# Opening the feed-forward inside the attention's last batch, in one block instead of two

## The edit

There is one block. Each engine's attention program calls `opening` at given slots of its last batch and of the pass behind it (slot numbers from 32 on are that pass). In these calls batch 0 of the feed-forward is opened: x1 loaded before group 3's stacks, statistics at slot 21, normalisation at 25, the four turned tiles at 27 to 30 (ScalarE their upper halves, VectorE the lower), the routing at 31 and 32, the upper halves of Wo and of w1 from 33 on, and the lower ones at 36, 41, 46 and 48. Tensors of the feed-forward are placed anew, so that those written early lie where the attention has been read, and waits on the attention's semaphores (`ends`) guard what is reused. The w2 split, the bases and everything else of the feed-forward follow when the attention's program is over. In batch 0, VectorE takes the statistics of batch 1 ahead of the hidden tiles and normalises it after the first instead of the fourth.

```diff
+        def sync(sp, opening):
...
                 for g in range(1, NG) if cur else ():
+                    if not nxt and g == NG - 1:
+                        opening(0)
                     for j in range(G):
                         stack_head(i, g, j)
                 for j in range(G) if nxt else ():
                     stack_head(i + 1, 0, j)
+                if cur and not nxt:
+                    opening(1)
 
             iterations(sp, body)
-            for t in range(TT):
-                sp.wait_ge(x1_stored[t], 16 * NB)
-
-        @block.gpsimd
-        def _(pool):
+
+        def gpsimd(pool, opening):
...
+                elif cur:
+                    opening()
...
+                    if not nxt:
+                        opening(slot if cur else 2 * H + slot)
...
+        ends = {"values": (av_full, NB * NG), "products": (qk_full, n_qk(NB - 1, NG - 1, 1)), "v": (v_full, NB * TT),
+                "reads": (wo_evac, NB * TT), "wo": (wo_full, NB * TT), "last k": (qk_evac, n_qk(NB - 1, NG - 1, 1)),
+                "wo before": (wo_evac, (NB - 1) * TT)}
+        stacks_read = [(stacked[j], 16 * 2 * BLK * NB * NG) for j in range(G)]
+        Attention.programs = sync, gpsimd, tensor, scalar, vector
+        Attention.sems, Attention.ends, Attention.stacks_read, Attention.x1_stored, Attention.lin = sems, ends, stacks_read, x1_stored, lin
...
-            load_x1(0, 0)
-            sp.dma_start(wo_raw, Wo.rearrange("(p t) n -> p t n", t=DT)).then_inc(wo_in, 16)
+            if opening == 0:
+                for t in range(TT):
+                    sp.wait_ge(x1_stored[t], 16)
+                sp.wait_ge(*ends["v"])
+                load_x1(0, 0)
+                return
+            if opening == 1:
+                sp.wait_ge(*ends["products"])
+                sp.dma_start(wo_raw, Wo.rearrange("(p t) n -> p t n", t=DT)).then_inc(wo_in, 16)
+                return
             load_expert(0, 0, first=True)
+            for t in range(TT):
+                sp.wait_ge(x1_stored[t], 16 * NB)
             iterations(body)(sp)
...
+            def rstds(n):
                 pool.wait_ge(mv_done, n_tok(n, TT - 1))
                 nc.gpsimd.tensor_tensor(vare[:], mv[:, :, 1], eps_c[:], ALU.add).then_inc(vare_done, 1)
                 pool.wait_ge(vare_done, n + 1)
                 nc.gpsimd.tensor_tensor(rstd[:], vare[:], mhalf[:], ALU.pow).then_inc(rstd_done, 1)
-                if isinstance(n, int) and n == 0:
+
+            def prepare(n, par):
+
+                if not (isinstance(n, int) and n == 0):
+                    rstds(n)
+                else:
                     pool.wait_ge(bo_ready, 1)
+                    pool.wait_ge(w2_split, CHUNKS - DT)
...
+            if opening:
+                pool.wait_ge(*ends["products"])
+                identity(nc, pool, ident, ident_ready)
+                nc.gpsimd.memset(eps_c[:], EPS).then_inc(pool_consts, 1)
+                nc.gpsimd.memset(mhalf[:], -0.5).then_inc(pool_consts, 1)
+                pool.wait_ge(pool_consts, 2)
+                pool.dma_start(wp1[:], Wp1.rearrange("(t p) n -> p t n", p=P)).then_inc(consts_in, 16)
+                pool.dma_start(wp2[:], Wp2).then_inc(consts_in, 16)
+                pool.dma_start(bp1_c[:], bp1.rearrange("(p a) -> p a", a=1)).then_inc(consts_in, 16)
+                pool.dma_start(bp2_r[:], bp2.rearrange("(a n) -> a n", a=1)).then_inc(consts_in, 16)
+                pool.dma_start(bo_row[:], bo.partition_broadcast(P)).then_inc(consts_in, 16)
+                pool.dma_start(gate[:, 0:1], g_ffn.partition_broadcast(P)).then_inc(consts_in, 16)
+                rstds(0)
+                return
...
+                            if t == 0 and j == BANKS - 2:
+                                pe.wait_ge(*ends["reads"])
...
-            pe.wait_ge(ident_ready, 2)
-            pe.wait_ge(consts_in, 16 * 6)
-            for t in TURNED:
-                turn(0, t)
-            route_hidden(0)
-            route_logits(0)
-            pe.wait_ge(wo_split, 1)
+            if opening is not None:
+
+                if opening == 27:
+                    pe.wait_ge(ident_ready, 2)
+                    pe.wait_ge(*ends["wo before"])
+                    pe.wait_ge(*ends["last k"])
+                if 27 <= opening <= 30:
+                    if opening > 28:
+                        pe.wait_ge(xt_evac, opening - 28)
+                    turn(0, TURNED[opening - 27], free[0 if opening % 2 else 2])
+                if opening == 31:
+                    pe.wait_ge(consts_in, 16 * 6)
+                    pe.wait_ge(xt_evac, TT)
+                    route_hidden(0)
+                if opening == 32:
+                    route_logits(0)
+                if opening == 36:
+                    pe.wait_ge(logit_done, 1)
+                return
             iterations(body)(pe)
...
-            for t in TURNED:
-                turned(0, t)
-            route_hidden(0)
-            route_exp(0)
-            act.wait_ge(wo_in, 16)
-            nc.scalar.activation(wo[0][:], wo_raw, ACT.Copy).then_inc(wo_hi, 1)
-            for c in range(CHUNKS):
+            if opening is not None:
+                if opening == 27:
+                    for read in stacks_read:
+                        act.wait_ge(*read)
+                    act.wait_ge(*ends["last k"])
+                if 27 <= opening <= 30:
+                    turned(0, TURNED[opening - 27], free[0 if opening % 2 else 2])
+                if opening == 31:
+                    act.wait_ge(consts_in, 16 * 6)
+                    route_hidden(0)
+                    nc.scalar.activation(gate[:, 1:2], gate[:, 0:1], ACT.Tanh).then_inc(gate_ready, 1)
+                if opening == 32:
+                    route_exp(0)
+                if opening == 33:
+                    act.wait_ge(wo_in, 16)
+                    nc.scalar.activation(wo[0][:], wo_raw, ACT.Copy).then_inc(wo_hi, 1)
+                    for c in range(DT):
+                        weights(0, c)
+                return
+            act.wait_ge(*ends["values"])
+            for c in range(DT, CHUNKS):
                 weights(0, c)
+            act.wait_ge(*ends["reads"])
+            for t in range(TT):
+                act.wait_ge(x1_stored[t], 16 * NB)
             iterations(body)(act)
...
+                first = isinstance(b, int) and b == 0
+                if first:
+                    statistics(1, 1)
                 for j in range(FT):
                     hidden(b, j)
-                    if nxt and j == 0:
+                    if nxt and j == 0 and not first:
                         statistics(b + 1, 1 - par)
-                    if nxt and j == 3:
+                    if nxt and j == (0 if first else 3):
                         normalise(b + 1, 1 - par)
...
-            statistics(0, 0)
-            normalise(0, 0)
-            for t in TURNED:
-                turned(0, t)
-            route_logits(0)
-            route_choice(0)
+            if opening is not None:
+                if opening == 21:
+                    dve.wait_ge(*ends["products"])
+                    statistics(0, 0)
+                if opening == 25:
+                    normalise(0, 0)
+                if opening == 27:
+                    for read in stacks_read:
+                        dve.wait_ge(*read)
+                    dve.wait_ge(*ends["last k"])
+                if 27 <= opening <= 30:
+                    turned(0, TURNED[opening - 27], free[0 if opening % 2 else 2])
+                if opening == 32:
+                    route_logits(0)
+                    route_choice(0)
+                if opening == 36:
+                    dve.wait_ge(wo_hi, 1)
+                    nc.vector.tensor_tensor(wo[1][:], wo_raw, wo[0][:].bitcast(F32), ALU.subtract).then_inc(wo_split, 1)
+                    weights(0, 0)
+                if opening in (41, 46, 48):
+                    weights(0, 1 + (41, 46, 48).index(opening))
+                return
             dve.wait_ge(gate_ready, 1)
             nc.vector.tensor_scalar(gate[:, 2:3], gate[:, 1:2], SHARE, None, ALU.mult).then_inc(share_ready, 1)
             dve.wait_ge(share_ready, 1)
             nc.vector.tensor_scalar(bo_row[:], bo_row[:], gate[:, 2:3], None, ALU.mult).then_inc(bo_ready, 1)
-            dve.wait_ge(wo_hi, 1)
-            nc.vector.tensor_tensor(wo[1][:], wo_raw, wo[0][:].bitcast(F32), ALU.subtract).then_inc(wo_split, 1)
             bases(0, 0)
-            for c in range(CHUNKS):
+            dve.wait_ge(*ends["values"])
+            for c in range(DT, CHUNKS):
                 weights(0, c)
             iterations(body)(dve)
...
+        attention = Attention.programs
+        with sems, nc.Block() as block:
+            @block.sync
+            def _(sp):
+                attention[0](sp, lambda step: sync(sp, step))
+                sync(sp)
...
+            @block.vector
+            def _(dve):
```

(119 more changed lines are left out.)

## The program it belongs to

```
# x, ctx: (16, 512, 512) fp32; 16 heads of 32; NAV 128; 8 experts; hidden width 1024
x = x + tanh(g_xattn) * cross_attention(layernorm(x), ctx, ctx, mask)   # q, k, v, softmax, values, Wo
n = layernorm(x)
probs = softmax(gelu(n[:, -1, :] @ Wp1 + bp1) @ Wp2 + bp2)
sel = argmax(probs)                                      # one expert for each batch
h = gelu(n @ W1[sel] + b1[sel])
out = (h @ W2[sel] + b2[sel]) @ Wo + bo
x = x + tanh(g_ffn) * (n + 0.3 * out)
```

## The kernel as it stood

| | before |
|---|---|
| median of 3 runs | 2858.23 us (2851.9 to 2860.03) |
| profiled execution, its own time | 2866.24 us |
| span of the profile | 2864.7 us |
| TensorE (PE) busy | 2718.9 us, 95% |
| ScalarE (ACT) busy | 2013.9 us, 70% |
| VectorE (DVE) busy | 1780.6 us, 62% |
| GpSimd (POOL) busy | 373.8 us, 13% |

### Profiler output for the unedited kernel

The page is one execution under the profiler, slowest core; times in us unless marked ns, Lnnn a source line. Parts: engine busy times, 40 slices in busy tenths (PEclk is TensorE's granted clock), DMA queues, the critical chain, the costliest instruction groups (busy, mean ns, idle before and its releaser), DMA issues. The chain is left out here.

```text
span 2864.7 us, 51001 instructions
## 1 busy us (share of the span) xinstructions
PE 2718.9 (95%) x15264; PEld 2119.0 (74%) x15264; DVE 1780.6 (62%) x3832; ACT 2013.9 (70%) x3481; POOL 373.8 (13%) x487
## 2 busy tenths in 40 slices
PE   6899999999999999999999999958999999999999
PEld 5676776777767777777677776637888888888887
DVE  5566656666566565665666656547666766676664
ACT  5777878777778787877777777736555655565553
POOL 1011111111111111111111111111110011001110
PEclk9999999999999999999999999979999999999999
DMA  5233323333333233332433333323323332333231
GB/s 157 68 89 104 104 73 104 91 99 93 82 106 98 82 93 98 92 103 66 115 84 96 92 88 95 86 77 126 107 89 137 108 107 88 134 108 110 88 130 47
DMA packets 139064, 280.13 MB, mean 98 GB/s; under 512 B 37248, under 2 KB 37248, under 8 KB 138816
## 3 DMA queue, kind: packets, MB, share of 16 engines
q1 hardware_dynamic: 116688, 206.78, 24.0%
q0 software_dynamic: 22256, 72.12, 8.5%
HBM read 144.55 MB, written 33.55 MB: 62 GB/s over the span
## 5 line engine op out<-in xcount | busy, mean ns | idle before, releaser
L532 DVE CUSTOM_DVE_ANT_0 a_prob<-a_psS,a_maskb 128x512 f32<-128x512 f32 x1024 | 666.5, 689 | 684.1 <-PE a_psS L344 654.3
L465 ACT ACTIVATE a_prob<-a_prob,a_nbias 128x512 f32<-128x512 f32 x1024 | 732.0, 717 | 111.0 <-DVE a_nbias L532 96.3
L474 ACT ACTIVATE a_pT<-a_psT 128x1024 f32<-128x1024 f32 x512 | 523.4, 1022 | 113.8 <-PE a_psT L352 109.8
L352 PE MATMUL a_psT<-a_ident,a_prob 128*128 128x128 f32 x4096 | 543.1, 276 | 55.3 <-ACT a_pT L474 53.7
L352 PEld LDWEIGHTS a_psT<-a_ident,a_prob 128*128 128x128 f32 x4096 | 472.2, 142 | 135.1 <-ACT a_pT L474 72.5
L344 PE MATMUL a_psS<-a_k_stack,a_q_stack 96*128 96x512 f32 x1024 | 373.5, 443 | 20.9 <-DMA a_k_stack<-a_k_st_lo 13.0
L363 PE MATMUL a_psC<-a_pT,a_v 128*32 128x512 f32 x2048 | 234.8, 599 | 7.1 <-ACT a_pT L474 7.1
L862 PE MATMUL f_lin<-f_xnT_hi,f_w_hi 128*128 128x512 f32 x512 | 200.0, 391 | 13.3 <-DVE f_w_lo L1072 13.3
L862 PE MATMUL f_lin<-f_hT_hi,f_w_hi 128*128 128x512 f32 x512 | 204.7, 400 | 0.0
L862 PE MATMUL f_lin<-f_hT_hi,f_w_lo 128*128 128x512 f32 x512 | 200.0, 391 | 0.0
L862 PE MATMUL f_lin<-f_xnT_lo,f_w_hi 128*128 128x512 f32 x512 | 199.8, 390 | 0.0
(11 more groups left out here) (147 smaller groups left out, 4643.4 us busy)
## 6 DMA issues: line engine op xcount, KB each, us to landing
f_raw<-in_L_ffn_W SPq DMA_DIRECT2D x128, 512.0 KB, 5.7
a_q_stack<-a_q_st_hi SPq DMA_DIRECT2D x512, 64.0 KB, 2.0
a_k_stack<-a_k_st_hi SPq DMA_DIRECT2D x512, 64.0 KB, 2.0
a_tile<-in_x POOLq DMA_DIRECT2D x96, 256.0 KB, 4.2
a_tile<-in_ctx POOLq DMA_DIRECT2D x64, 256.0 KB, 2.9
a_q_stack<-a_q_st_lo SPq DMA_DIRECT2D x256, 64.0 KB, 2.0
a_k_stack<-a_k_st_lo SPq DMA_DIRECT2D x256, 64.0 KB, 2.0
f_base<-x SPq DMA_DIRECT2D x16, 1024.0 KB, 5.6
```

The source lines that it names most:

```text
L352: mm = nc.tensor.transpose(psT[:, qt % 2, kt * P:(kt + 1) * P], prob[:, qt, kt * P:(kt + 1) * P], ident[:])
L465: nc.scalar.activation(prob[:, qt], prob[:, qt], ACT.Exp, bias=nbias[:, h % 2, qt:qt + 1], scale=-1.0, accum_out=rsum[:, qt, h:h + 1]).the ...
L474: nc.scalar.activation(out, psT[:].rearrange("p q (k c) -> p q k c", k=TT), ACT.Copy).then_inc(t_evac, 1)
L532: nc.vector.tensor_tensor_reduce(prob[:, qt], psS[:, qt % 2], maskb[:, qt], -SCALE, 3e38, ALU.add, ALU.min, nbias[:, h % 2, qt:qt + 1]).th ...
```

## On the chip

Faster: a run takes 0.82% less time than it did.

The changed kernel takes 2834.95 us (median of 5 runs, 2827.57 to 2841.11) against 2858.61 us before (5 runs, 2851.9 to 2864.78): 0.9918 of the time, 95% interval 0.9893 to 0.9943, or 16 to 31 us saved. The profiled execution took 2827.57 us, its span is 2826.0 us.

What follows compares the result with a forecast made beforehand. It took a chain of dependent steps that leaves TensorE idle as the bound, no engine being full. 34.6 + 3 - 3 - 4 - 7 = 23.6 us off 2858.2 gave 2834.6 us, range 2825 to 2846.

Steps and rivals of the forecast that it cites:

- The main cause: Between the last output product and first expert product, a dependent chain idles TensorE; the whole 34.6 us were to go.
- The clock: At the first expert matmuls, TensorE comes out of no pause and runs at full clock: about 3 us gained.
- Four turned tiles add about 0.75 us each: 3 us: At the last attention batch's end, ScalarE and TensorE, in a chain rather than full, take four turned tiles: 3 us paid.
- Two table loads of 1.28 us and a wait for the routing product: 4 us: In front of the attention's last transposed copy, Gelu and tanh table loads plus a routing wait: 4 us paid.
- TensorE then waits before the second expert layer: 7 us: GpSimd's bias additions wait for the w2 split, delaying the second batch's reciprocal deviation, VectorE and then TensorE: 7 us paid.

## Afterwards

### Why the prediction was right in its total and wrong in several of its terms

The prediction was 2834.6 us, the kernel takes 2834.95, against 2858.61 before. The agreement is better than its terms deserve: they were off by up to 7 us and cancelled in part. Where a trace is read below, a slot is half a head of the attention's last batch, timed from the first exponential of the slot before it to its own.

**The main cause, as predicted.** For 34.6 us between the attention's last output product and the first expert product TensorE had nothing to do but the turned tiles and the routing, and waited for the rest; now the expert product starts 0.16 us before the last output product ends. What closed the gap is the work that was moved under the attention and not the merging of the blocks. With one block and all of the opening put behind the attention, the kernel took 2856.64 us against 2857.41 before (ratio 0.9993, interval 0.9973 to 1.0012) and its gap was 29.1 us. With the statistics and turned tiles inside the last batch but routing and load behind it, the gap was 14.8 us and the time 2855.32 us; with only VectorE's lower halves of Wo and w1 behind, 5.0 us. So the links of one serial chain were worth about 5.6 us of gap (meeting of the blocks), 14.3 (statistics, turned tiles), 9.8 (routing, load, upper halves) and 5.2 (lower halves). (The first may be too small: with all of it behind the attention, GpSimd's issues of constants stood in front of the reciprocal deviation, and VectorE waited 4.06 us for it where it had waited 1.45. Without these 2.6 us it would be 8.2 and the second 11.7, an estimate.) In time the first two bring nothing that the runs can show (2855.32 us, ratio to the kernel before 0.9987, interval 0.9963 to 1.0012), as the statistics and turned tiles lengthen the attention by 10 us; the gain comes with the links behind them, which could not be moved without them.

**The clock: there, but smaller.** I took 3 us for expert matmuls that no longer start from a pause. The first one took 0.77 us, behind 38 us with a granted clock of 0.60, and 0.39 us at 1.00 with the change; the first layer fell from 23.2 to 21.5 us. These are 1.7 us. The stretch up to ScalarE's second eviction of the second layer fell by 2.76 us in all. What the other 1.1 us are stays open: with the second batch's statistics put back to their old place the stretch took 40.4 us instead of 39.4, but at a mean granted clock of 0.96 instead of 1.00, and it was 0.92 before the change.

**"Four turned tiles add about 0.75 us each: 3 us": mis-sized.** Slots 28 to 31 grew from 11.3 to 17.3 us, by 6.0. I counted the operations, and what counts is the loop they were put into: ScalarE writes a tile's upper half, VectorE waits for it to take the lower half and only then takes the next maxima, and ScalarE waits for these. Each slot held 1.4 to 1.5 us of idle ScalarE. With nothing but VectorE's part moved one slot later, the four slots took 11.6 us instead of 17.3. The clock does not explain them: with the change they took 4.27, 4.28 and 4.27 us at granted clocks of 0.78, 0.82 and 0.98. (Before the change two of these slots ran at a granted clock of about 0.5; with the whole opening behind the attention and the clock at 1.00, the four took 9.6 us, so that measured against this the price was 7.7 us and the shift gave back 5.7 of them.) A further 2.25 us that I left out are the statistics and the normalisation themselves: slot 22 began 1.92 us later, as VectorE took 2.8 us of statistics in front of the next maxima, and the normalisation took 3.85 us for four tiles, with GpSimd's additions beside it, where it took 1.92 alone. The last 1.4 us of the 9.59 us that the attention's end grew by lie behind slot 31, where the last transposes and values ran at a lower granted clock.

**"Two table loads of 1.28 us and a wait for the routing product: 4 us": did not occur.** From slot 31's exponential to the last values it is 5.63 us with the table loads, 5.62 with them moved behind the attention and 5.57 with the whole opening behind it. (Before the change it was 4.74: the last eight transposes took 1.07 us there and 1.94 with the change, at a granted clock of 0.50 from 1875 to 1885 us, and they took 1.88 with the whole opening behind the attention too.) In the timeline of the changed kernel:

```profile
1877.48 1.28 ACT L1008 ACT_TABLE_LOAD   x1
1877.60 1.94 PE L357 MATMUL a_psT<-a_ident,a_prob 128*128 128x128 f32 x8 [1.62 <-ACT a_pT L480]
...
1879.58 1.02 ACT L480 ACTIVATE a_pT<-a_psT 128x1024 f32<-128x1024 f32 x1 [0.46 <-PE a_psT L357]
```

ScalarE switched tables while the last transposes, on TensorE from 1877.60 to 1879.54, were what it had to wait for in any case; it even idled 0.46 us after. The Trainium skill, on the page "ScalarE: Activation LUTs", section "What ACT_TABLE_LOAD costs", has about 1283 ns for a load, and with a drain of about 1380 ns some 2.66 us for a switch. This trace agrees with the load, 1.28 us, but not with the switch: from the end of ScalarE's copy ahead of the load (1877.46) to the next activation (1878.77) it is 1.31 us. The load was free here, where its engine waited for another. With transposes at their full pace, 1.07 us for eight, ScalarE would by an estimate from these rows have come 0.4 us late (ready at 1879.12, the transposes done at 1878.67).

**"TensorE then waits before the second expert layer: 7 us": did not occur.** The second layer began 25.7 us behind the first expert product, 28.7 before the change; TensorE still idled about 2.5 us ahead of it and early in it, as before (2.7). I held that GpSimd's bias additions, now waiting for the w2 split, would delay the second batch's normalisation. I took over the durations at which the two engines had run side by side (for the w2 lower halves those of w1's, 10.20 us for four). Kept apart, four bases take 2.74 us (4.76 before), four w2 lower halves 7.66 and the additions 5.04 (7.89 before), so that VectorE was through 12.9 us behind the first expert product, before the first hidden tile was there. With GpSimd's wait taken away the bases took 4.82 us, the lower halves 9.66 and the additions 7.96, and the second layer began 1.7 us later. This is as the Trainium skill has it on "SBUF — State Buffer", section "SBUF: two separate sides": of a VectorE operation with two SBUF inputs and a GpSimd operation that reads SBUF, the one that starts first holds the shared ports for the whole instruction and the other is blocked. The trace shows the cost on both sides and nothing of the lock itself.

**The sum.** Predicted: 34.6 + 3 - 7 - 7 = 23.6 us. By the traces, read from one common instruction: 34.78 + 2.76 - 9.59 = 27.95 us, less 1.15 us in the rest of the span = 26.8. The timed medians say 23.7, interval 16 to 31. So my total lies 3 us from the traces' own sum: 7 us too much for the later stall, 2.6 too little for the attention's end, and 1.15 us in the rest of the span that I had not counted. Part of the distance to the timed 23.7 may be the one trace: in two other executions, of programs that are the same up to there, the attention's end took 2.2 to 2.3 us more than the trace of the change has, at a lower clock. The match to 0.4 us is luck within a scatter of 14 us between runs.

**Left open.** The rest of the span is 1.1 us longer in all seven traces of changed kernels (885.33 to 885.41 us) than in the one trace of the kernel before (884.26). None of the edits moved it. It is spread evenly: from one batch's first hidden product to the next one's it is 57.49 us before and 57.55 after, batch by batch, which speaks for something that the changed program repeats in each batch rather than for chance. What it is, is not shown.

### What to carry to other kernels

When two phases meet, write down the serial chain between the last product of one and the first of the next, and price each link by its wait: here merging the blocks alone gave nothing that could be measured, while hiding all links gave 24 us; follow the chain to its end, as the first links moved alone gave nothing either. Work put into a loop that passes from engine to engine costs what it adds to the loop, not what it takes by itself: place the consumer's part behind whatever the loop waits for next, as one slot's shift gave back 5.7 us. Do not carry over durations from a stretch where VectorE and GpSimd ran side by side to one where they will not.

### What the runs showed of the hardware that was not expected

- Executions reached one and the same instruction, 1,813 to 1,831 us into the span, up to 18 us apart, and from there went on within 0.03 us of each other for five slots. What sets them apart is TensorE's granted clock, which fell to 0.50 for a few us at a time, in some batches of the attention and not in others. The same batch (from its first exponential to the next batch's) before and after the change, and such a stretch in it; the columns are length, PE, PEld, DVE, ACT, POOL, PEclk, DMA share, GB/s:

```profile
845.51:961.46 115.95, 111.60 (x688) 84.36 (x688) 72.49 (x187) 90.74 (x180) 15.73 (x23) 0.99 0.34 93
931.50:934.50 3.00, 3.00 (x12) 2.51 (x12) 2.33 (x7) 2.23 (x6) 0.00 (x0) 0.50 0.48 129
...
839.82:954.33 114.51, 109.95 (x688) 82.96 (x688) 72.47 (x187) 90.56 (x181) 15.73 (x23) 1.00 0.34 94
```

The times of the runs go with it: of 19 runs of the kernel before, the fastest took 2844.27 us at a mean granted clock of 0.991 and the slowest 2867.03 at 0.983. So spans of single profiles can't be compared below some 20 us. Distances from a common instruction can, as long as the clock in them is alike; where it wasn't, the same six slots took 20.9 us at 0.92 and 23.3 at 0.71.
- VectorE's normalisation of four tiles, which has one SBUF tensor as its input, went from 1.92 to 3.85 us when GpSimd added biases beside it for 2.70 us. In the timeline of the changed kernel:

```profile
1849.93 2.70 POOL L266 TENSOR_TENSOR a_spare<-a_spare,a_bo_row 128x512 f32<-128x512 f32 x2
...
1849.98 3.85 DVE L1096 TENSOR_SCALAR f_xn<-f_base,f_mv,f_rstd 128x512 f32<-128x512 f32 x4
```

- TensorE's granted clock fell in stretches where TensorE waited in every slot (0.78 from 1861 to 1880 us with the change, 12.50 us busy of 19) and was 0.96 over the turned tiles' slots once the waits were shortened (10.47 of 15 us busy). It cost nothing in these slots: they took 4.28 us at 0.82 and 4.27 at 0.98.
